# Rows of one partition side by side in HBM, and keep-warm matrix products spread behind the keys' transfers

## The chip, the cores and the metric

The kernel runs on 8 cores of one Trainium2 chip (two dies of four cores). Each core runs the same program on its own inputs, without exchange between cores. The metric is the device time of the slowest core, in microseconds (us). The engines are named as in the profile: PE is TensorE, DVE is VectorE, ACT is ScalarE, POOL is GpSimd, SP is the sync engine, which issues all transfers here.

## The reference

One transformer layer of attention and a mixture of experts, each with a norm before and behind it:

```python
x = x + layernorm(attention(layernorm(x), Wq, Wkv, null_kv, Wout))
x = x + layernorm(ffn(layernorm(x), gate_w, w1, w2, w3, sw1, sw2, sw3))
```

`x` is 2 x 1024 x 128, all float32. The attention has 16 heads of 64 for the queries and one shared head, whose keys are also its values; a learned key `null_kv` stands ahead of the 1024, and the mask is causal. The feed-forward part takes, for each token, the two best of 8 experts (hidden size 352), plus a shared expert (hidden size 192), each `silu(t @ a) * (t @ c) @ b`.

## The kernel before

**Who does what.** A core takes one of the two sequences and every fourth token of it: 256 own tokens (`x_own`) against the 1024 keys of the sequence (`x_keys`, in an order of the core's own). All matrix products of the layer are made of a rounded high part and a low remainder (`_hi`, `_lo`), so that most quantities exist twice.

**The beginning.** SP issues the transfers in one written order: `x_keys` in three parts (`KEYS_AT_A_TIME`: tiles 0 and 1, tiles 2 and 3, tiles 4 to 7, of 128 tokens each; L434), then `wide_f` (the identity, the key weights, the gate weights), a quarter of `wq`, `wide_b` (the masks), the rest of `wq`, and then the later weights: `w_up` in eight chunks, among which stand the own tokens (L442), `wout` (L443), `select`, and the down weights `sw2` and `w2` (L449).

VectorE takes statistics of the key tiles as they land (`statistics`, L1267), ScalarE the square roots (L552), and both normalize the tiles into `xn`. In VectorE's program the statistics of tiles 4 to 7 stand ahead of the scales of tiles 0 to 3, so no tile is normalized until the third part has landed. On ScalarE, the rounding of the key weights (L614), which waits for `wide_f`, and a normalized tile (L609) stand ahead of the square root of tiles 4 to 7. TensorE transposes the eight tiles (L960, two groups of four), then makes keys (L965) and the first quad's queries (L779).

**Keep-warm products.** `keep_warm(n, bank)` (L950) issues n products of 128x512 bf16 on a constant; nobody reads what they write. 24 of them stand at the start of TensorE's program, ahead of the transposes, and 3 ahead of the first maximum unit.

**Maxima and scores.** The 16 heads go in 4 quads. For each quad, 14 units (`maximum_unit`, L794) multiply queries by keys into one of three rotating banks of `misc`, and VectorE reduces each to the maxima of its rows (L1188, L1192); a unit waits for the bank that VectorE frees. Then the maxima are transposed (`turn_maxima`, L802) and VectorE spreads them as an extra row of the queries (`spread_rows`, L1213). The scores (L837, L841) follow with ScalarE's exponentials (L662, L669), and the weighted sum of values (L893). The units of quad q + 1 are made among the score steps of quad q. For the first quad the units stand alone, and among them: behind unit 5 the transposes of the keys to values (L993, L995), behind unit 6 the first transpose of maxima, behind units 9 and 10 the first two score steps. The part behind attention (projection, norm, gates, up and down products of 24 pieces) fills the time from about 78 us.

Constants of the order around the change:

```python
KEYS_AT_A_TIME = ((0, KB // 4), (KB // 4, KB // 2), (KB // 2, KB))
WARM = (24, 3, 3, 8)
...
pe.wait_ge(eps_ready, 1)
keep_warm(WARM[0], misc[:, MB - 1, :])
pe.wait_ge(wide_loaded, 16)
```

## Time and profile before

| | us |
|---|---|
| median of 3 runs (lowest, highest) | 127.59 (127.52, 129.07) |
| the profiled execution, its own time | 128.82 |
| its span, slowest core (first to last instruction) | 127.0 |
| spans of its eight cores | 123.0 to 127.0 |
| PE busy in the span | 117.0 (92%) |
| DVE, POOL, ACT busy | 91.0, 79.9, 77.6 |
| DMA moved | 8.07 MB in 6692 packets, 25.6% of 16 engines |

The profile is of one execution. Busy time of PE contains the wait of pipelined products for each other, so a busy PE is not PE at its peak. "PEclk" and "clock" give TensorE's granted clock as a share of 2.4 GHz; 0.50 is 1.2 GHz. Times of the rows below are counted from the start of a core's span. A row with "xN" holds N instructions that follow each other on its engine; the words in brackets are the idle time before it and what ended that.

### The profile page before, as it was taken

The numbers are of one execution on the slowest core, as the hardware profiler recorded it, in microseconds if no ns is written. First come the engines' busy times: TensorE is split into PE (matmuls) and PEld (weight loads), VectorE is DVE, ScalarE is ACT, GpSimd is POOL, SyncE is SP. The second block draws the span as 40 slices with busy tenths as digits, with TensorE's granted clock in tenths as the row PEclk, the third lists the DMA queues.
The fourth block names the chain that finished last, engine by engine and source line by source line (L and its number), as shares of the span: only waits on it lengthen the run. The fifth ranks groups of instructions, "written<-read, shape, count | busy, mean of one in ns | idle before, by whom it ended". The sixth has DMA issues, their size and how long they took to land.

```text
span 127.0 us, 2343 instructions; the slowest of 8 cores (123.0 to 127.0 us)
## 1 busy us (share of the span) xinstructions
PE 117.0 (92%) x788; PEld 83.9 (66%) x788; DVE 91.0 (72%) x251; ACT 77.6 (61%) x166; POOL 79.9 (63%) x82
## 2 busy tenths in 40 slices
PE   6995999899999999999999999999989999999960
PEld 2333656767775675546754665879489999988950
DVE  5528588576869868793838994786548488999923
ACT  4017894757559647236685426164859899965681
POOL 6003691097998899990999629149090699957800
PEclk9999997799999999999999999999999999999998
DMA  3899999728404070210000000000000000000001
GB/s 77 174 219 276 251 212 320 212 48 209 104 0 121 8 203 1 45 40 0 5 0 0 0 0 0 8 0 0 0 5 0 0 0 0 5 3 0 0 0 41
DMA packets 6703, 8.21 MB, mean 65 GB/s; under 512 B 412, under 2 KB 5596, under 8 KB 6692
## 3 DMA queue, kind: packets, MB, share of 16 engines
q1 hardware_dynamic: 6692, 8.07, 25.6%
q8 instruction: 6, 0.10, 0.3%
q14 instruction: 5, 0.04, 0.1%
HBM read 7.15 MB, written 0.13 MB: 57 GB/s over the span
## 4 chain that ended last, share of the span: by engine, by line
PE 60%; POOL 11%; DVE 9%; issue 7%; DMA 5%; ACT 4%; POOLq 1%; SPq 1%; DVEq 0%
PE o_ps L893 11%; POOL probs L545 11%; PE misc L794 9%; PE scores L841 8%; PE scores L837 7%; DMA xk_sb<-x_keys 5%; PE scores L1098 4%; PE misc L893 3%; PE misc L808 2%; DVE q_hi L1213 2%; PE misc L779 2%; PE scores L865 2%; PE misc L941 2%; DVE misc L1188 2%; PE scores L950 1%
## 5 line engine op out<-in xcount | busy, mean ns | idle before, releaser
L419 POOL TENSOR_TENSOR psums<-psums,probs 128x512 f32<-128x512 f32 (+6 forms) x27 | 29.9, 1108 | 9.8 <-ACT probs L669 3.5
L669 ACT ACTIVATE probs<-scores 128x512 f32<-128x512 f32 (+3 forms) x20 | 15.3, 768 | 14.7 <-PE scores L865 7.8
L545 POOL TENSOR_TENSOR probs<-probs,comb_wide 128x256 f32<-128x256 f32 x22 | 18.5, 873 | 6.6 <-ACT comb_wide L740 4.5
L1188 DVE CUSTOM_DVE_ANT_0 misc<-misc,wideb_sb 128x258 f32<-128x258 f32 (+2 forms) x32 | 14.6, 470 | 9.3 <-PE misc L794 9.2
L480 POOL TENSOR_TENSOR wu_lo<-wu_raw,wu_hi 128x752 fp32r<-128x752 f32 x8 | 14.3, 1787 | 4.4 <-ACT wu_hi L584 4.4
L837 PE MATMUL scores<-q_split,keys_both 128*128 128x512 f32 (+3 forms) x48 | 16.5, 376 | 0.0
L841 PE MATMUL scores<-q_hi,keys_both 128*128 128x512 f32 (+3 forms) x48 | 15.7, 368 | 0.7 <-DVE q_hi L1213 0.6
L1404 DVE TENSOR_TENSOR q_split<-probs,q_hi 128x256 fp32r<-128x256 f32 (+1 forms) x24 | 14.9, 643 | 1.2 <-ACT q_hi L728 1.2
L1192 DVE TENSOR_REDUCE m_part<-misc 128x1 f32<-128x384 f32 (+2 forms) x24 | 12.9, 552 | 1.0 <-PE misc L794 0.9
L794 PE MATMUL misc<-keys_both,q_split 128*128 128x258 f32 (+5 forms) x42 | 11.6, 362 | 0.6 <-DVE m_part L1188 0.6
L893 PE MATMUL o_ps<-probs,v_sb 128*64 128x256 f32 (+6 forms) x108 | 12.0, 352 | 0.0
L662 ACT ACTIVATE psums<-scores 128x512 f32<-128x512 f32 (+1 forms) x6 | 4.4, 740 | 11.6 <-PE scores L865 7.4
L728 ACT ACTIVATE q_hi<-probs 128x256 fp32r<-128x256 f32 (+1 forms) x24 | 9.6, 418 | 3.0 <-POOL probs L545 2.9
L841 PEld LDWEIGHTS scores<-q_hi,keys_both 128*128 128x128 f32 x48 | 9.4, 200 | 3.1 <-issue 1.6
L837 PEld LDWEIGHTS scores<-q_split,keys_both 128*128 128x128 f32 x48 | 9.1, 197 | 2.0 <-issue 0.8
L1098 PE MATMUL scores<-xo_hi,wu_hi 128*128 128x256 f32 (+1 forms) x46 | 9.6, 290 | 0.8 <-DVE probs L1398 0.4
L1398 DVE TENSOR_TENSOR probs<-xk_sb,scores 128x256 f32<-128x256 f32 (+1 forms) x23 | 9.2, 410 | 1.4 <-ACT xk_sb L717 1.4
L950 PE MATMUL misc<-key_scale 128*128 128x512 bf16 x27 | 9.1, 508 | 1.0 <-POOL eps_sb L469 1.0
L893 PEld LDWEIGHTS o_ps<-probs,v_sb 128*64 128x64 f32 x108 | 6.5, 136 | 4.7 <-issue 2.9
L794 PEld LDWEIGHTS misc<-keys_both,q_split 128*128 128x128 f32 x42 | 6.6, 189 | 4.3 <-issue 2.4
L717 ACT ACTIVATE xk_sb<-scores 128x256 f32<-128x256 f32 (+1 forms) x23 | 8.6, 381 | 1.1 <-DVE probs L1398 0.8
L1098 PE MATMUL scores<-xo_hi,wu_lo 128*128 128x256 f32 (+1 forms) x46 | 9.1, 279 | 0.0
(195 smaller groups left out, 261.8 us busy)
## 6 DMA issues: line engine op xcount, KB each, us to landing
wu_raw<-w_up SPq DMA_DIRECT2D x8, 376.0 KB, 6.7
q_hi<-q_split SPq DMA_DIRECT2D x3, 256.0 KB, 4.7
wout_sb<-wout SPq DMA_DIRECT2D x1, 512.0 KB, 10.5
heads_out<-select SPq DMA_DIRECT2D x1, 504.0 KB
psums<-wq SPq DMA_DIRECT2D x1, 384.0 KB, 7.6
xk_sb<-x_keys SPq DMA_DIRECT2D x2, 128.0 KB, 3.0
xk_sb<-x_keys SPq DMA_DIRECT2D x1, 256.0 KB, 6.8
wideb_sb<-wide_b SPq DMA_DIRECT2D x1, 168.5 KB, 6.5
```

The costliest lines, as they stand in the source:

```text
L419: eng.tensor_tensor(acc, acc, probs[:, step_no[s] % NPB, off:off + w], ALU.add).then_inc(summed, 1)
L480: pool.tensor_tensor(wu_lo[:, :, chunk(c)], wu_raw[:, c % NRAW, :, :], wu_hi[:, :, chunk(c)].bitcast(F32), ALU.subtract).then_inc(up_low, 1)
L545: pool.tensor_tensor(hidden[0:rows, i % NH, :], hidden[0:rows, i % NH, :], comb_wide[0:rows, gate, :], ALU.mult).then_inc(scaled, 1)
L669: done = act.activation(probs[:, step_no[s] % NPB, 0:total(parts) - first], step_cols(s)[:, first:total(parts)], ACT.Exp)
L794: mm = pe.matmul(bank[:, 0:n], queries_now[:, g * P:(g + 1) * P], k_hi[:, c0:c0 + n], start=True, stop=True)
L837: pe.matmul(dst, k_hi[:, kb * P:(kb + 1) * P], q_split[:, q % QB, cols], start=first, stop=False, skip_group_check=True)
L841: return pe.matmul(dst, k_lo[:, kb * P:(kb + 1) * P], q_hi[:, par, cols], start=False, stop=True, skip_group_check=True)
L893: mm = pe.matmul(bank[odd * DH:(odd + 1) * DH, dst], v_sb[:, kb, :], parity_of(src, odd), start=kb == 0 and (t0 == 0 or q == QUADS - 1), s ...
L1098: mm = pe.matmul(up_bank(i)[0:rows, m, :], weights[:, m, c0:c0 + rows], tokens[:], start=m == 0 and weights is wu_hi and tokens is xo_hi, ...
L1188: dve.tensor_tensor_reduce(out=bank, in0=bank, in1=maskn[:, 3 * P + 2 - n:], scale=1.0, scalar=LOWEST, op0=ALU.add, op1=ALU.max, accum_out ...
L1192: dve.tensor_reduce(part, bank, AX_X, ALU.max).then_inc(unit_max, 1)
L1404: dve.tensor_tensor(hidden_lo[0:rows, i % NHS, :], hidden[0:rows, i % NH, :], hidden_hi[0:rows, i % NHS, :].bitcast(F32), ALU.subtract).th ...
```

## The change

Three edits, in one diff. The first lays out `x_keys`, `x_own`, `wout` and `w2` on the host so that all rows that go to one partition stand side by side (`rows_together`): row p of the new array holds rows p, 128 + p, 256 + p and so on of the old one. The tiles in SBUF get the same contents as before. A partition's part of a transfer of the keys becomes one piece of 1 KB (first two transfers) or 2 KB (third) where it was two or four pieces of 512 bytes. The second edit cuts the 24 keep-warm products at the start to 16, and adds waits for the three transfers of the keys, behind which 0, 4 and 8 products stand. The third adds one keep-warm product behind each of the maximum units 4, 7 and 8 of the first quad.

```diff
-    TOK, D = x_own.shape
-    N = x_keys.shape[0]
+    TOK, D = out.shape
+    N = x_keys.shape[1] // D * P
...
-    WARM = (24, 3, 3, 8)
+    WARM = (16, 3, 3, 8)
+    WARM_LOADED, WARM_UNITS = (0, 4, 8), (4, 7, 8)
...
-                sp.dma_start(xk_sb[:, t0:t1, :], x_keys[t0 * P:t1 * P, :].rearrange("(t p) d -> p t d", p=P)
+                sp.dma_start(xk_sb[:, t0:t1, :], x_keys[:, t0 * D:t1 * D].rearrange("p (t d) -> p t d", d=D)
                              ).then_inc(loaded, 16)
...
-                    sp.dma_start(x_sb[:], x_own.rearrange("(t p) d -> p t d", p=P)).then_inc(own_loaded, 16)
-                    sp.dma_start(wout_sb[:], wout.rearrange("(p k) n -> k p n", k=P)).then_inc(wout_loaded, 16)
+                    sp.dma_start(x_sb[:], x_own.rearrange("p (t d) -> p t d", d=D)).then_inc(own_loaded, 16)
+                    sp.dma_start(wout_sb[:], wout.rearrange("k (p n) -> k p n", n=D)).then_inc(wout_loaded, 16)
...
-                    sp.dma_start(down_w[:, min(gated):max(gated) + 1, :], w2.rearrange("(i p) d -> p i d", p=P)
+                    sp.dma_start(down_w[:, min(gated):max(gated) + 1, :], w2.rearrange("p (i d) -> p i d", d=D)
                                  ).then_inc(down_loaded, 16)
...
             keep_warm(WARM[0], misc[:, MB - 1, :])
+            for loaded, n in zip(keys_loaded, WARM_LOADED):
+                pe.wait_ge(loaded, 16)
+                keep_warm(n, misc[:, MB - 1, :])
...
+                if i in WARM_UNITS:
+                    keep_warm(1, scores[:, 0, 1, :])
...
+    def rows_together(a):
+        return np.ascontiguousarray(a.reshape(-1, P, a.shape[1]).transpose(1, 0, 2).reshape(P, -1))
```

TensorE's program at the start of the kernel, before the change (`misc<-key_scale` are the keep-warm products, `scores<-wide_sb,xn` the transposes of the normalized keys):

```order
L950 MATMUL misc<-key_scale 128x512 [waits eps_ready]
L950 MATMUL misc<-key_scale 128x512 x23
L960 MATMUL scores<-wide_sb,xn 128x128 [waits norm_done,wide_loaded]
L960 MATMUL scores<-wide_sb,xn 128x128 [waits norm_done]
L960 MATMUL scores<-wide_sb,xn 128x128 [waits norm_act]
```

and the same place now:

```order
L951 MATMUL misc<-key_scale 128x512 [waits eps_ready]
L951 MATMUL misc<-key_scale 128x512 x15
L951 MATMUL misc<-key_scale 128x512 [waits keys_loaded1,keys_loaded0]
L951 MATMUL misc<-key_scale 128x512 x3
L951 MATMUL misc<-key_scale 128x512 [waits keys_loaded2]
L951 MATMUL misc<-key_scale 128x512 x7
L964 MATMUL scores<-wide_sb,xn 128x128 [waits norm_done,wide_loaded]
```

The block of 24 has become three blocks of 16, 4 and 8, 28 in all, and the last two wait for transfers; the transposes stand behind all of them as before.

TensorE's program among the maximum units of the first quad (`misc<-keys_both,q_hi`), from unit 4 on, before the change:

```order
L794 MATMUL misc<-keys_both,q_hi 128x258 [waits unit_max,kv_high]
L794 MATMUL misc<-keys_both,q_hi 128x384 [waits unit_max,kv_high]
L993 MATMUL scores<-wide_sb,kf 8x64 [waits kv_copied]
L995 MATMUL o_ps<-wide_sb,kf 128x64 x8
L794 MATMUL misc<-keys_both,q_hi 128x258 [waits unit_max,kv_high]
L802 MATMUL misc<-wide_sb,m_all 8x128 [waits unit_max,m_ready]
L794 MATMUL misc<-keys_both,q_hi 128x384 [waits unit_max,kv_high]
L794 MATMUL misc<-keys_both,q_hi 128x386 [waits unit_max,kv_high]
L794 MATMUL misc<-keys_both,q_hi 128x512 [waits rows_ready,kv_high]
L837 MATMUL scores<-q_split,keys_both 128x512 [waits q_copied,q_low]
```

and now:

```order
L795 MATMUL misc<-keys_both,q_hi 128x258 [waits unit_max,kv_high]
L951 MATMUL scores<-key_scale 128x512
L795 MATMUL misc<-keys_both,q_hi 128x384 [waits unit_max,kv_high]
L999 MATMUL scores<-wide_sb,kf 8x64 [waits kv_copied]
L1001 MATMUL o_ps<-wide_sb,kf 128x64 x8
L795 MATMUL misc<-keys_both,q_hi 128x258 [waits unit_max,kv_high]
L803 MATMUL misc<-wide_sb,m_all 8x128 [waits unit_max,m_ready]
L795 MATMUL misc<-keys_both,q_hi 128x384 [waits unit_max,kv_high]
L951 MATMUL scores<-key_scale 128x512
L795 MATMUL misc<-keys_both,q_hi 128x386 [waits unit_max,kv_high]
L951 MATMUL scores<-key_scale 128x512
L795 MATMUL misc<-keys_both,q_hi 128x512 [waits rows_ready,kv_high]
```

One product without a wait stands ahead of unit 5, one ahead of unit 8 and one ahead of unit 9. SP issues the same transfers in the same order.

## Rows read from the trace of the kernel before

**Rows 1.** Spans of cores and mean granted clock of TensorE.

```profile
core 0: 123.1 us, clock 0.994
core 1: 127.0 us, clock 0.984
...
core 3: 126.2 us, clock 0.977
...
core 5: 123.3 us, clock 0.998
```

**Rows 2.** Chain of waits of core 1: start us, length us, what.

```profile
1.74 6.81 DMA xk_sb<-x_keys
8.57 0.87 DVE stats L1267 x4
...
11.61 0.84 PE scores L960 x4
```

**Rows 3.** Core 1 in order of time: start us, us, engine, line, operation [idle before].

```profile
6.90 1.83 PEld L950 LDWEIGHTS misc<-key_scale 128*128 128x128 bf16 x9 [0.25 <-issue]
...
8.99 0.31 ACT L614 ACTIVATE wkv_hi<-wide_sb 128x128 fp32r<-128x128 f32 x1 [3.11 <-DMA wide_sb<-wide_f]
...
9.75 0.49 ACT L609 ACTIVATE xn<-xk_sb,shift,rstd 128x128 f32<-128x128 f32 x1 [0.31 <-DVE shift L1275]
...
10.15 0.28 ACT L552 ACTIVATE std<-mv,eps_sb 128x4 f32<-128x4 f32 x1
...
10.38 0.75 PE L960 MATMUL scores<-wide_sb,xn 128*128 128x128 f32 x4 [1.16 <-DVE xn L1288]
...
26.37 0.69 DVE L1213 TENSOR_TENSOR q_hi<-misc,wide_sb 8x512 fp32r<-8x512 f32 x1 [0.48 <-PE misc L802]
```

**Rows 4.** Core 5 in order of time.

```profile
5.54 0.84 DVE L1267 BATCH_NORM_STATS2 stats<-xk_sb 128x6 f32<-128x128 f32 x4
...
9.03 1.04 PE L960 MATMUL scores<-wide_sb,xn 128*128 128x128 f32 x8
...
15.31 0.41 PE L794 MATMUL misc<-keys_both,q_hi 128*128 128x384 f32 x1 [0.16 <-DVE m_part L1188]
...
18.09 0.47 PE L794 MATMUL misc<-keys_both,q_hi 128*128 128x512 f32 x1 [0.30 <-DVE q_hi L1213]
...
22.64 0.69 DVE L1213 TENSOR_TENSOR q_hi<-misc,wide_sb 8x512 fp32r<-8x512 f32 x1 [0.48 <-PE misc L802]
```

**Rows 5.** Core 0 in order of time.

```profile
9.15 0.84 PE L960 MATMUL scores<-wide_sb,xn 128*128 128x128 f32 x4 [0.20 <-DVE xn L1288]
...
22.36 0.69 DVE L1213 TENSOR_TENSOR q_hi<-misc,wide_sb 8x512 fp32r<-8x512 f32 x1 [0.48 <-PE misc L802]
```

**Rows 6.** Stretches of core 1: PE, PEld, DVE, ACT, POOL busy; PEclk, DMA share, GB/s.

```profile
20.00:21.00 1.00, 0.74 (x2) 0.64 (x3) 0.94 (x3) 0.45 (x3) 0.21 (x1) 0.76 1.05 325
21.00:22.00 1.00, 1.00 (x5) 0.87 (x4) 0.91 (x3) 0.00 (x0) 0.00 (x0) 0.50 1.08 317
```

**Rows 7.** Core 3 in order of time.

```profile
9.02 0.31 ACT L614 ACTIVATE wkv_hi<-wide_sb 128x128 fp32r<-128x128 f32 x1 [2.80 <-DMA wide_sb<-wide_f]
...
11.29 1.16 PE L960 MATMUL scores<-wide_sb,xn 128*128 128x128 f32 x4 [0.48 <-DVE xn L1288]
...
25.45 0.69 DVE L1213 TENSOR_TENSOR q_hi<-misc,wide_sb 8x512 fp32r<-8x512 f32 x1 [0.48 <-PE misc L802]
```

**Rows 8.** Stretches of core 3.

```profile
8.00:10.00 2.00, 0.00 (x0) 0.00 (x0) 1.73 (x12) 0.98 (x4) 0.00 (x0) 1.00 0.95 258
...
12.00:14.00 2.00, 2.00 (x7) 1.32 (x6) 1.38 (x2) 1.50 (x4) 0.66 (x2) 0.50 0.91 241
```

**Rows 9.** Stretch of core 5.

```profile
20.00:24.00 4.00, 3.77 (x31) 2.49 (x30) 3.45 (x9) 3.63 (x7) 2.07 (x2) 1.00 0.99 280
```

**Rows 10.** DMA queue of core 0, two stretches: packets, MB, share of 16 engines.

```profile
q1 hardware_dynamic: 527, 0.26, 57.0%
...
q1 hardware_dynamic: 594, 1.11, 97.6%
```

More of the change, by code:

```diff
@@ L82, in sandwich_layer @@
     SHID = sw2.shape[0]
-    HID = w2.shape[0] // E
+    HID = w2.shape[1] // D * P // E
     K_SCALE = float(DH) ** -0.5
@@ L1449 @@
             select[half + owner, g, np.arange(P)] = 1
+    def rows_together(a):
+        return np.ascontiguousarray(a.reshape(-1, P, a.shape[1]).transpose(1, 0, 2).reshape(P, -1))
     same = {
         "wq": np.asarray(L0_attn_Wq),
-        "wide_f": None, "wide_b": None, "wout": np.asarray(L0_attn_Wout),
+        "wide_f": None, "wide_b": None, "wout": rows_together(np.asarray(L0_attn_Wout)),
         "w_up": np.ascontiguousarray(np.stack([side_by_side(L0_ffn_sw1, L0_ffn_w1),
                                                side_by_side(L0_ffn_sw3, L0_ffn_w3)], axis=1)),
-        "sw2": np.asarray(L0_ffn_sw2), "w2": np.asarray(L0_ffn_w2).reshape(E * HID, D), "select": select,
+        "sw2": np.asarray(L0_ffn_sw2), "w2": rows_together(np.asarray(L0_ffn_w2).reshape(E * HID, D)), "select": select,
     }
@@ L1486 @@
         in_maps.append({
-            "x_own": np.ascontiguousarray(x[b, c::per]), "x_keys": x[b, order], **same,
+            "x_own": rows_together(x[b, c::per]), "x_keys": rows_together(x[b, order]), **same,
             "wide_b": wide(spans_b, [(0, np.eye(P)), (0, mask_t), (0, mask_n), (0, mask_e)], bf16),
```

## The prediction, made before the changed kernel was run

> **What bounds the kernel now.** I read four views: the span of each core, the chain of waits that ended last, the instructions in order of time of four cores for the first 27 us, and busy time with the granted clock by stretches. The time is that of the slowest core, and the eight cores do the same work, yet their spans run from about 123 to 127.0 us [rows 1]. So the question is where core 1 loses its 4 us. Take one landmark in every core: the second L1213 on VectorE, which spreads the second quad's maxima. Core 1 reaches it at 26.37, core 5 at 22.64, core 0 at 22.36, core 3 at 25.45 [rows 3, 4, 5, 7]. Span less landmark is 100.7 in core 1 (127.0 - 26.37), 100.7 in core 5 (123.3 - 22.64), 100.7 in core 0 and 100.7 in core 3 [rows 1]. Behind the landmark nothing differs, although the later weights reach the cores at different times; the whole spread is made in the first 27 us. The chain of core 1 says how it begins: 6.81 us of waiting for the keys, then the statistics L1267 at 8.57, then the second four transposes of the keys at 11.61 [rows 2].
>
> Two things make the spread. First, when the last of the three key transfers lands: the statistics of the second half start at 8.57 in core 1 and at 5.54 in core 5 [rows 2, 4]. Second, TensorE's clock. From the second transposes to the landmark core 0 needs 22.36 - 9.15 = 13.21 us [rows 5], core 1 26.37 - 11.61 = 14.76 [rows 2, 3], core 3 25.45 - 11.29 = 14.16 [rows 7]. Core 1 was granted 0.76 and then 0.50 of full speed, that is 1.2 of 2.4 GHz, from late in its 20th microsecond [rows 6]; core 3 had 0.50 between 12 and 14 [rows 8]. So the low clock costs 1.55 us in core 1 and 0.95 in core 3. What came before the falls: in core 3 TensorE did nothing at all from 8 to 10 us, because its 24 keep-warm products had ended and the keys weren't there [rows 8]; in core 1 it was in the chain of maximum units, where short products wait for VectorE (0.16 us before one and 0.30 before another in core 5, at the same place) [rows 4].
>
> **The change, part by part.**
>
> *Keep-warm products ahead of the keys.* 24 become 16, then 4 behind the second key transfer and 8 behind the third, 28 in all. At full clock one takes (1.83 - 0.10) / 8 = 0.216 us [rows 3]. In a core whose keys come late, the 8 start when the third transfer lands and need 8 x 0.216 = 1.73 us. The first transpose starts 10.38 - 8.57 = 1.81 us behind the statistics [rows 2, 3], so they fit with 0.08 to spare and cost nothing there; what hides them is VectorE's statistics and ScalarE's square root. If that cover were gone they would cost up to 1.73. In a core whose keys come early TensorE itself is the limit: core 5 had its keys at 5.54 but began to transpose at 9.03, at the end of its 24 products [rows 4]. Four more cost it 4 x 0.216 = 0.86 us. What the 8 buy is that TensorE has no idle stretch just before the transposes; the idle stretch lies between the first 20 and the third landing instead, and is shorter by what the 8 take.
>
> *Three products behind units 4, 7 and 8 of the maxima.* They add 3 x 0.216 = 0.65 us of work in the stretch before core 1's fall. The first stands ahead of a unit that waited 0.16 us, the other two ahead of one that waited 0.30 [rows 4]. What doesn't fit is 0.05 and 0.13; I take 0.15 in all (bounds 0, if VectorE is the limit anyway, and 0.65). Queued behind them is the first score step, which ScalarE's exponentials wait for; those are late by the same 0.15.
>
> *Does the clock then hold?* The falls came in 2 places in the cores shown, and work is added at both. Core 5 and core 0 went through both at full clock with the old gaps, core 5 at 1.00 from 20 to 24 too [rows 9], so the margin is small and a product per gap should be enough. I take the 1.55 us as gained in full (bounds 0 and 1.55).
>
> *Keys of one partition together.* The same bytes, in rows of 1 and 2 KB instead of 512 bytes: 384 packets for 1024. Here the trace of before has no such packets of keys. Core 0 moved 527 packets of the keys, 0.26 MB, from 1.5 to 3.0 us in 57.0% of 16 engines: 0.57 x 24 us / 527 = 26 ns each, 53 ns per KB. From 20 to 24 us the larger packets of other weights took 0.976 x 64 us / 1.11 MB = 56 ns per KB [rows 10]. So per byte nothing is sure to be won, and the lower bound is 0. But the DMA engines were only 57% busy while the keys flowed, so the transfer isn't bound by bytes alone, and in core 1 the last of it landed 3 us behind core 5's, for the same bytes. Fewer packets leave fewer to be held up. The upper bound is 3.0 us, core 5's landing. I take 1.0, nearer to the lower bound because the wide rows of other tensors travel in the same queue and were held up too.
>
> The Trainium skill, DMA: Bandwidth & Descriptors, Specifications, gives 512 bytes as the smallest transfer at line rate, and its section Why small descriptors are slow (HBM only) charges some 3 cycles per packet beside one cycle for 32 bytes. That speaks against this part of the change: an estimate from it is 76 cycles for four packets of 512 bytes and 67 for one of 2048, 12% of the keys' time, 0.2 us, and core 1's sum would be 125.4 and not 124.6.
>
> *Own tokens, output weights, gated down weights.* They are waited for well behind the landmark, where the eight cores agree to 0.1 us whatever their transfers did; I cost them at nothing, and had they no cover the three would be worth less than 1 us.
>
> *What is late next.* `wide_f`, unchanged and queued behind the keys, stands ahead of ScalarE's rounding of the key weights, and behind that on ScalarE is the square root that the second half of the keys needs. In core 3 the rounding began at 9.02 having waited 2.80 us for it [rows 7]. From its start the way to the second transposes holds at least the rounding, 0.31, and a normalized tile, 0.49, both on ScalarE ahead of the square root L552, and from that 11.61 - 10.15 = 1.46 [rows 2, 3]: 2.26 us, so 11.3. That is when core 3 transposed anyway.
>
> **The sum.** Core 1: 127.0 - 1.55 (clock) - 1.0 (keys) + 0.15 (three products) = 124.6. Core 5: 123.3 + 0.86 + 0.15 = 124.3. That is a floor for any core whose products start slowly, as core 5's did, whose 24 ran until 9.03 (24 x 0.216 would be 5.2 us): earlier keys can't help it. The profiled execution took 128.82, which is 1.8 more than its span, and its span would give 126.4. But the median of before is 127.59, 1.2 lower; less the same 1.8 its slowest core needs some 125.8, so its keys came earlier, or its clock fell less, and only 125.8 - 124.3 = 1.5 lie above the floor. I take 124.3 + 1.8 = 126.1, 1.2% below the median.
>
> **The rivals.**
> 1. *The keys or `wide_f` land as late as before, the clock holds.* For it: the row per byte above and the shared queue. Against: 1.5 to 3 us between cores for the same bytes. Core 1 then has 127.0 - 1.55 + 0.15 = 125.6, core 3 about 11.3 + 13.2 + 0.15 + 100.7 = 125.4; with 1.8 that is 127.2 to 127.4 beside 128.82, and 126.2 to 126.9 beside the median. 27%.
> 2. *The low clock stays in one late core,* as the falls differ from core to core and a product of 0.2 us may miss them. 127.0 - 1.0 + 0.15 = 126.2, or 0.85 less: 126.8 from the median. 8%.
> 3. *More than forecast:* all the cores' first products are at full clock early, so that the 28 products end before 9.2, and the keys are in by 7. Then spans are about 7 + 117.1 = 124.1 or less at the slowest and down to 123.3, core 0's kind: 124.6 to 125.1. 12%.
> 4. *Slower.* The mechanism: bigger packets hold an engine longer, so one engine that stalls delays more of the keys; TensorE, through its 20 products, idles until they land, the clock falls as in core 3, and the 8 products then run at half speed, ahead of the transposes, 1.7 us longer. With the clock held a core's span is its landing plus 125.6 - 8.57 = 117.1, so it decides at a landing of 10; there the time is that of before, and with the fall and the 8 slow products 2 to 3 us more, 130.1. For it is the idle stretch of core 3; against it, no core had its keys later than 8.57. 5%.
>
> **How the numbers follow.** The forecast has 48%, at 125.0 to 126.9; the rivals 27, 8, 12 and 5%. About 2% is what a measurement of this kernel tells from no change: 125.04 and 130.14. Below the first lie most of rival 3 and a little of the forecast, 17%; above the second the worse part of rival 4, 4%; between, 79%. The range of 8 in 10 reaches from 124.7 (rival 3) to 127.3 (rivals 1 and 2 beside a profile like this one).
>
> **What the changed profile would show.** Right: no stretch at 0.50 ahead of the last microseconds in any core; span less landmark still 100.7 or so; the statistics of the second half at 7.6 or before in the slowest core; the transposes right behind the eight products; the unit after 8 late by 0.1 to 0.2. Wrong: a stretch at 0.50 between 10 and 24 us in any core (the clock step); third landings still near 8.5 (the keys step); landings early but ScalarE waiting for `wide_f` until 9 (rival 1); first transposes beyond 10.1 in cores with early keys (the floor is higher than I say); or a tail other than 100.7, which would mean that the other three layouts matter.

## The result, and the profile after

| | before | changed |
|---|---|---|
| median, us (lowest to highest, runs) | 127.98 (127.52 to 129.07, 4) | 125.91 (125.87 to 125.95, 4) |
| the profiled execution, its own time | 128.82 | 125.95 |
| its span, slowest core | 127.0 | 124.2 |
| spans of its eight cores | 123.0 to 127.0 | 122.7 to 124.2 |
| DMA packets, share of 16 engines | 6692, 25.6% | 4452, 24.1% |

The ratio is 0.985, interval 0.981 to 0.988: faster by 1.5%, with the whole interval below 1. The prediction was 126.1 us. The runs of before in this comparison had a median of 127.98; in the three later comparisons it was 129.17, 128.58 and 127.88. So each run below goes with its own comparison. The changed kernel's runs lie much closer together than those of before. One further execution of the changed kernel, in a later comparison, took 137.87 us with two cores at a mean granted clock of 0.83; this slow execution is left out of every number here.

Spans by core of the changed kernel, to be read beside [rows 1]:

```profile
core 0: 124.2 us, clock 0.995
core 1: 123.8 us, clock 0.993
...
core 3: 123.8 us, clock 0.992
...
core 5: 122.7 us, clock 0.988
```

Core 1 fell from 127.0 to 123.8 and core 3 from 126.2 to 123.8; now core 0 is the slowest. Core 0 in order of time (start us, us, engine, line, operation, idle before; lines have moved by up to six, so that the statistics L1267 are L1273, the transposes L960 are L964, the landmark L1213 is L1219 and the keep-warm products are L951):

```profile
0.98 9.09 PE L951 MATMUL misc<-key_scale 128*128 128x512 bf16 x28 [0.98 <-POOL eps_sb L470]
6.59 0.87 DVE L1273 BATCH_NORM_STATS2 stats<-xk_sb 128x6 f32<-128x128 f32 x4 [1.55 <-DMA xk_sb<-x_keys]
7.54 0.31 ACT L615 ACTIVATE wkv_hi<-wide_sb 128x128 fp32r<-128x128 f32 x1 [2.17 <-DMA wide_sb<-wide_f]
9.90 1.04 PE L964 MATMUL scores<-wide_sb,xn 128*128 128x128 f32 x8
23.52 0.69 DVE L1219 TENSOR_TENSOR q_hi<-misc,wide_sb 8x512 fp32r<-8x512 f32 x1 [0.48 <-PE misc L803]
```

All eight transposes stand in one row with no idle time before it, right behind the 28 products. In all eight cores they start so, between 8.34 and 9.90, and in seven of them TensorE never waits for a normalized key, as it did for 0.48 before core 1's second four [rows 2, 3]. The exception is core 4, the one whose products ended first. There the weight load for the second four waits 0.37, and the eight take 1.58 instead of 1.04:

```profile
9.07 0.65 PEld L964 LDWEIGHTS scores<-wide_sb,xn 128*128 128x128 f32 x4 [0.37 <-DVE xn L1294]
```

Core 0's landmark is at 23.52 and 124.2 - 23.52 = 100.7, the tail of before. Core 1, the slowest of before:

```profile
4.96 0.84 DVE L1273 BATCH_NORM_STATS2 stats<-xk_sb 128x6 f32<-128x128 f32 x4
9.47 1.04 PE L964 MATMUL scores<-wide_sb,xn 128*128 128x128 f32 x8
23.09 0.69 DVE L1219 TENSOR_TENSOR q_hi<-misc,wide_sb 8x512 fp32r<-8x512 f32 x1 [0.48 <-PE misc L803]
```

Its keys were there by 4.96 at the latest, where before they were not until 8.57. Its stretches (PE, PEld, DVE, ACT, POOL busy with counts; granted clock, DMA share, GB/s) are to be read beside [rows 6], of the same core, and [rows 8], the same times in core 3:

```profile
8.00:10.00 2.00, 2.00 (x13) 1.22 (x12) 0.90 (x4) 0.52 (x2) 0.72 (x1) 1.00 1.02 289
12.00:14.00 2.00, 2.00 (x13) 1.29 (x12) 0.79 (x2) 1.57 (x4) 1.82 (x2) 1.00 1.07 234
20.00:21.00 1.00, 1.00 (x10) 0.77 (x7) 0.73 (x4) 0.78 (x2) 0.00 (x0) 1.00 0.95 366
21.00:22.00 1.00, 0.79 (x4) 0.52 (x4) 1.00 (x5) 1.00 (x3) 0.00 (x0) 1.00 0.75 301
```

The clock is 1.00 where core 1 had 0.76 and 0.50, and where core 3 had 0.50. No core shows 0.50 anywhere from the rise at the start until its last microseconds. The queue of core 0 from 1.5 to 3.0 us, to be read beside the first row of [rows 10]:

```profile
q1 hardware_dynamic: 274, 0.26, 67.5%
```

The same 0.26 MB in half the packets, but they kept the engines busy for longer: 0.675 x 24 us / 0.26 MB is 62 ns per KB, where it was 53. That alone is no gain; how the keys still come earlier is the subject of the second group of experiments.

### The profile page after: what moved, and what is told of

Read it like the earlier page. It is cut to its first block, busy times and chain, and to the rows that moved or that the text cites. A ratio compares the mean times of both kernels' runs of the same rounds, so it can differ in the third digit from the quotient of the medians.

```text
span 124.2 us, 2357 instructions; the slowest of 8 cores (122.7 to 124.2 us)
## 1 busy us (share of the span) xinstructions
PE 116.0 (93%) x795; PEld 83.2 (67%) x795; DVE 90.8 (73%) x251; ACT 77.4 (62%) x166; POOL 80.0 (64%) x82
## 3 DMA queue, kind: packets, MB, share of 16 engines
q1 hardware_dynamic: 4452, 8.07, 24.1%
## 4 chain that ended last, share of the span: by engine, by line
PE 70%; POOL 12%; issue 6%; DVE 5%; ACT 4%; POOLq 1%; DVEq 0%
PE o_ps L894 12%; POOL probs L546 12%; PE misc L795 10%; PE misc L951 8%; PE scores L842 8%; PE scores L838 7%; PE scores L1104 4%; PE misc L894 3%; PE misc L809 2%; PE misc L780 2%; PE scores L951 2%; DVE q_hi L1219 2%; PE misc L942 2%; PE scores L866 2%; PE misc L803 1%
## 5 line engine op out<-in xcount | busy, mean ns | idle before, releaser
L838 PE MATMUL scores<-q_split,keys_both 128*128 128x512 f32 (+3 forms) x48 | 15.9, 363 | 0.0
L842 PE MATMUL scores<-q_hi,keys_both 128*128 128x512 f32 (+3 forms) x48 | 15.1, 353 | 0.7 <-DVE q_hi L1219 0.6
L842 PEld LDWEIGHTS scores<-q_hi,keys_both 128*128 128x128 f32 x48 | 8.9, 188 | 3.0 <-issue 1.6
L951 PE MATMUL misc<-key_scale 128*128 128x512 bf16 x31 | 9.9, 491 | 1.0 <-POOL eps_sb L470 1.0
L838 PEld LDWEIGHTS scores<-q_split,keys_both 128*128 128x128 f32 x48 | 8.6, 188 | 2.0 <-issue 0.8
```

Source lines behind the costliest of these rows:

```text
L838: pe.matmul(dst, k_hi[:, kb * P:(kb + 1) * P], q_split[:, q % QB, cols], start=first, stop=False, skip_group_check=True)
L842: return pe.matmul(dst, k_lo[:, kb * P:(kb + 1) * P], q_hi[:, par, cols], start=False, stop=True, skip_group_check=True)
L951: pe.matmul(bank.rearrange("p (j n) -> p j n", j=CH // P), some, some.unsqueeze(1).broadcast_to([P, CH // P, P]), start=True, stop=True, s ...
```

## Two limits, and what was in doubt

The profile after suggests this theory: a core's span is the later of two chains. By the keys, it is the start of the second half's statistics plus 117.0 (core 1 of before gives 127.0 - 1.55 - 8.57 = 116.9, the slowest core of the kernel with the products alone, below, 125.5 - 8.48 = 117.0). By TensorE's own products, it is the start of the transposes plus 124.2 - 9.90 = 114.3. The low clock adds 1.55 to either if it falls among the units. With the profiles of all the runs below, 14 in all with eight cores each, the later of the two sums meets the span within 0.3 us in every core whose clock held, except for two cores of the kernel with eight fewer products. Four things were open: which edit brings what, whether the clock is held by the three products or by those behind the keys, why the keys land earlier, and which of the two limits sets the time now. "Landing" below is the start of the statistics of the keys' second half, over the eight cores of the profiled execution; there is one profile for each kernel.

## Experiments: the parts, and the clock

**The layouts alone.** All four new layouts; 24 products ahead of the keys, none behind units 4, 7 and 8.

```diff
-    WARM = (16, 3, 3, 8)
-    WARM_LOADED, WARM_UNITS = (0, 4, 8), (4, 7, 8)
+    WARM = (24, 3, 3, 8)
+    WARM_LOADED, WARM_UNITS = (0, 0, 0), ()
...
-            for loaded, n in zip(keys_loaded, WARM_LOADED):
-                pe.wait_ge(loaded, 16)
-                keep_warm(n, misc[:, MB - 1, :])
```

> The four layouts alone; the 24 products stand in one block as before, no waits, none among the maximum units. My theory (earlier keys and a held clock are two separate gains): the statistics of the second half start by 6.7 us in every core, no core idles long ahead of the transposes, so no low clock at 10 to 14 us; but with the old gaps among the units some core is still granted 0.50 somewhere from 17 to 24 us and pays 1.55 us for it. Slowest core at most 123.3 + 1.55 = 124.9, time about 126.5. Rival A (the layout is the whole gain, the clock held because the keys came): no core at 0.50 before the end, 24 products end 0.86 earlier than 28, so spans of at most 123.3 and a time of 125.1, below the full change's 125.9. Rival B (the products are the whole gain): 128.0, as before.

**The products alone.** The changed products, all four tensors in their old layout.

> The moved and added products alone, all layouts as before. My theory: the third part of the keys lands as late as before, its statistics up to 8.6 us; the clock holds in all cores; a late core's span is its start of the statistics plus 117.0, so 125.6 at 8.57 and a time of 127.4 in a run with keys as late as the profiled one, 126.5 to 127 otherwise. Rival A (layout is the whole gain): 128.0, with a stretch at 0.50 in some core. Rival B (products are the whole gain): 125.9 with all spans below 124.3. Rival C (a core idles from the end of its first 20 products until the keys, and the clock falls there): 0.50 in a stretch at 10 to 14 us, and 128 or above.

**No products behind units 4, 7 and 8.**

```diff
-    WARM_LOADED, WARM_UNITS = (0, 4, 8), (4, 7, 8)
+    WARM_LOADED, WARM_UNITS = (0, 4, 8), ()
```

> The full change without the three products behind units 4, 7 and 8. My theory: they hold the clock among the units, so without them one or two cores are granted 0.50 for some 3 us from 17 to 24 us and end 1.55 us later; where that is a core whose products start slowly the slowest span is 124.2 + 1.5 = 125.7 and the time 127.4, otherwise 126 to 126.9. Rival (the clock holds without them, since the blocks behind the keys already keep TensorE busy): no core at 0.50, time 125.9, the three products being worth nothing either way.

**All 28 in one block,** ahead of the keys and with no wait for them; the three behind the units stay.

```diff
-    WARM = (16, 3, 3, 8)
-    WARM_LOADED, WARM_UNITS = (0, 4, 8), (4, 7, 8)
+    WARM = (28, 3, 3, 8)
+    WARM_LOADED, WARM_UNITS = (0, 0, 0), (4, 7, 8)
...
-            for loaded, n in zip(keys_loaded, WARM_LOADED):
-                pe.wait_ge(loaded, 16)
-                keep_warm(n, misc[:, MB - 1, :])
```

> The full change, but the 28 products stand in one block without waits for the keys. In the profile of the full change TensorE never stood idle between its blocks in a core: the 28 products end between 8.4 and 10.1 and the transposes follow at once. My theory: the waits change nothing now, 125.9 within 0.2, spans 122.7 to 124.2. Rival (the waits hold the clock by placing work late): a stretch at 0.50 between 10 and 14 us in some core and a time over 126.5.

| run (before: 129.17) | median us | ratio, interval | mean landing | latest |
|---|---|---|---|---|
| layouts alone | 126.87 | 0.985, 0.980 to 0.990 | 5.9 | 6.7 |
| products alone | 127.11 | 0.986, 0.981 to 0.991 | 7.2 | 8.5 |
| no products behind the units | 126.41 | 0.981, 0.976 to 0.986 | 6.1 | 6.8 |
| 28 in one block | 126.11 | 0.978, 0.973 to 0.983 | 6.1 | 7.6 |

Each edit alone gives two thirds to three quarters of the whole, and the sum of both (2.3 + 2.1) is more than the whole (3.1, by the block of 28), as it must be when they shorten two chains of which the later counts. Core 0, the slowest of the kernel with the products alone:

```profile
0.98 6.22 PE L951 MATMUL misc<-key_scale 128*128 128x512 bf16 x20 [0.98 <-POOL eps_sb L470]
8.48 0.87 DVE L1273 BATCH_NORM_STATS2 stats<-xk_sb 128x6 f32<-128x128 f32 x4 [2.57 <-DMA xk_sb<-x_keys]
8.50 1.90 PE L951 MATMUL misc<-key_scale 128*128 128x512 bf16 x8 [1.31 <-DMA xk_sb<-x_keys]
10.30 0.75 PE L964 MATMUL scores<-wide_sb,xn 128*128 128x128 f32 x4
```

The keys land as late as in core 1 of before, the clock holds, and the span is 8.48 + 117.0 = 125.5. The eight products fill the 1.82 us between the statistics and the first transpose and cost nothing there.

Without the three products behind the units, two of the eight cores lose the clock. Core 2, from 18 to 20 us, and its transposes and landmark:

```profile
18.00:20.00 2.00, 2.00 (x9) 1.66 (x8) 1.13 (x3) 0.00 (x0) 0.00 (x0) 0.50 1.11 403
```

```profile
8.41 1.04 PE L964 MATMUL scores<-wide_sb,xn 128*128 128x128 f32 x8
23.59 0.69 DVE L1219 TENSOR_TENSOR q_hi<-misc,wide_sb 8x512 fp32r<-8x512 f32 x1 [0.48 <-PE misc L803]
```

and core 5 of the same execution, which kept it:

```profile
9.01 1.07 PE L964 MATMUL scores<-wide_sb,xn 128*128 128x128 f32 x8
22.62 0.69 DVE L1219 TENSOR_TENSOR q_hi<-misc,wide_sb 8x512 fp32r<-8x512 f32 x1 [0.48 <-PE misc L803]
```

From the transposes to the landmark core 2 needs 15.18 and core 5 13.61: the low clock costs 1.57 (1.56 in core 7), the 1.55 of core 1 before. Both cores that fell had begun early, so this is no matter of late keys.

The executions without a profile say more, by the mean granted clock of each core over the whole execution. In the profiles of before and of this kernel the cores that fell have a mean of 0.977 to 0.984, and in all profiles the others have 0.988 or more. By that sign some core fell in five of this kernel's six executions (0.982 to 0.984), and none in any execution of the block of 28, of the changed kernel or of the products alone (0.988 or more in every core).

The 28 products in one block give the time of the changed kernel, with no stretch at 0.50 in the profile: it is the three products behind the units that hold the clock at this place, and the waits for the transfers change nothing that can be measured there. But in that run the last keys landed by 7.58 and TensorE stood idle ahead of the transposes for at most 0.41. Whether one block would also do with keys as late as 8.5, where the kernel with the products alone had the waits, no run tests. The layouts alone took 126.8 to 127.2 in six of eight executions and 125.4 and 126.0 in the other two. The profiled one is the lowest and shows no low clock. In each of the six the slowest core has a mean granted clock of 0.979 to 0.982, so it fell in them; at which place the mean doesn't say, and no trace shows it.

## Experiments: why the keys land earlier

**The changed kernel once more,** as the comparison for the next three.

> The full change once more, as the measure for the others on the same chip. All theories: 125.9 to 126.1, no core granted 0.50 before its last microseconds, spans below 124.4, TensorE's 28 products followed at once by the transposes in most cores.

**The keys' rows together, but with gaps.** The 512-byte rows of a partition stand in one region of 8 KB, each followed by 512 unused bytes, so that the keys travel in 1,024 packets of 512 bytes, as before the change.

```diff
-                sp.dma_start(xk_sb[:, t0:t1, :], x_keys[:, t0 * D:t1 * D].rearrange("p (t d) -> p t d", d=D)
+                sp.dma_start(xk_sb[:, t0:t1, :], x_keys[:, 2 * t0 * D:2 * t1 * D].rearrange("p (t two d) -> p t two d", two=2, d=D)[:, :, 0, :]
```

> The full change, but in HBM each 512 bytes of keys are followed by 512 unused ones: a partition's rows still lie in one region, yet the transfers are made of 1024 packets of 512 bytes, as before the change. Theory packets (fewer, larger packets bring the keys earlier): the statistics of the second half start as late as before the change in some core, up to 8.1 to 8.6 us, slowest span 125.1 to 125.6, time 126.9 to 127.3, like the products alone. Theory place (rows of a partition being neighbours in HBM brings them earlier): they start by 6.8 us in every core, time 125.9 to 126.1.

**The new layout for the keys alone;** own tokens, output weights and gated down weights as before the change.

> The full change with the new layout for the keys alone; own tokens, output weights and gated down weights are laid out as before. My theory (these three are waited for far behind and cost nothing): 125.9 to 126.1, span less landmark 100.7. Rival (their 256, 1024 and 704 packets crowd the queue when the maxima and scores of the first quad need other transfers): the tail grows and the time is above 126.4.

**The opposite of the gaps,** run later: the old order of rows, each at the start of its own 4,096 bytes.

```diff
-                sp.dma_start(xk_sb[:, t0:t1, :], x_keys[:, t0 * D:t1 * D].rearrange("p (t d) -> p t d", d=D)
+                sp.dma_start(xk_sb[:, t0:t1, :], x_keys[t0 * P:t1 * P, 0:D].rearrange("(t p) d -> p t d", p=P)
...
-            "x_own": rows_together(x[b, c::per]), "x_keys": rows_together(x[b, order]), **same,
+            "x_own": rows_together(x[b, c::per]), "x_keys": np.ascontiguousarray(np.pad(x[b, order], ((0, 0), (0, 7 * D)))), **same,
```

> The keys' rows in the order of before (one row of each partition after the other), but every row of 512 bytes at the start of a 4,096-byte stretch of its own, so that a transfer of one tile reads 128 rows spread over 512 KB instead of one block of 64 KB. Packets are those of before, 1,024 of 512 bytes. The rest is the changed kernel. Theory A, what counts is that the rows of one partition are neighbours: they are not here, so the statistics of the keys' second half begin as in the kernels with the old rows (7.06 and 7.23 us as a mean over the cores, 8.5 in the latest), and the time is that of the products alone, 126.8 to 127.3. Theory B, what counts is that a transfer doesn't read one solid block: the second half begins at 5.8 to 6.3 as a mean, as with the new rows, and the time is 125.8 to 126.1.

| run | median us | ratio, interval | mean landing | latest |
|---|---|---|---|---|
| the changed kernel again (before: 128.58) | 126.02 | 0.980, 0.977 to 0.982 | 6.1 | 7.4 |
| rows together with gaps (128.58) | 125.94 | 0.979, 0.976 to 0.981 | 6.1 | 6.8 |
| keys' layout alone (128.58) | 126.09 | 0.980, 0.978 to 0.983 | 6.0 | 7.5 |
| old order, spread rows (127.88) | 126.25 | 0.987, 0.984 to 0.990 | 6.8 | 7.8 |

The packets are not the cause. With gaps the keys take as many packets of the same size as in the kernel before, and they land as early as in the changed kernel. The latest core with gaps:

```profile
6.01 0.49 DVE L1273 BATCH_NORM_STATS2 stats<-xk_sb 128x6 f32<-128x128 f32 x2 [1.77 <-DMA xk_sb<-x_keys]
6.83 0.84 DVE L1273 BATCH_NORM_STATS2 stats<-xk_sb 128x6 f32<-128x128 f32 x4
```

What is left is where the rows stand in HBM: in the old order, one row of a partition is 64 KB behind the other; in both fast forms, 512 or 1,024 bytes. The eleven profiles with rows together, those of the next section among them, have mean landings of 5.7 to 6.2, the two with the old order 7.1 and 7.2. For where the time goes, here is core 0 between 4 and 6 us, first of the kernel with the products alone and so the old order, then with the gaps:

```profile
4.00:6.00 2.00, 2.00 (x10) 0.87 (x9) 1.10 (x8) 0.06 (x1) 0.00 (x0) 1.00 0.98 125
```

```profile
4.00:6.00 2.00, 2.00 (x9) 0.86 (x8) 0.43 (x3) 0.00 (x0) 0.00 (x0) 1.00 0.84 178
```

In this core the engines are busier in the slow form, 0.98 beside 0.84, and move 125 GB/s instead of 178. As means over the eight cores it is 155 and 124 GB/s in the two kernels with the old order, 195 and 179 in the two executions of the changed one, 187 with gaps. But over all eleven profiles with rows together the means reach from 147 to 208, so this rate goes with the order only roughly; the landing is what separates the two. With spread rows the rate is 142, and the landing of 6.8 lies between those with rows together and with the old order. Its slowest core was bound by it:

```profile
7.84 0.87 DVE L1273 BATCH_NORM_STATS2 stats<-xk_sb 128x6 f32<-128x128 f32 x4 [2.79 <-DMA xk_sb<-x_keys]
```

So this run didn't decide as it was meant to. To spread the rows may help a little, neighbourhood does more. The layouts also differ in the distance between neighbouring partitions: 512 bytes in the old order, 4 KB in the new one and with spread rows, 8 KB with gaps. No run separates this from the distance within a partition, and how the memory comes to either stays open. That the place of rows and not only their size can set the rate is also found in the Trainium skill, DMA: Bandwidth & Descriptors, Latency and other measured facts, which reports copies at half rate when the rows of neighbouring partitions were some large powers of two apart. In no run here do neighbouring partitions stand so far apart, so this kernel says nothing for or against its figures.

The keys' layout alone gives the time of the changed kernel (126.09 beside 126.02): the other three new layouts are worth nothing here.

## Experiments: which limit is next

**Four more products behind the third transfer,** 32 in all, and **four fewer,** 24 in all.

```diff
-    WARM_LOADED, WARM_UNITS = (0, 4, 8), (4, 7, 8)
+    WARM_LOADED, WARM_UNITS = (0, 4, 12), (4, 7, 8)
```

> The changed kernel with 12 instead of 8 products behind the third key transfer. Theory A, the products themselves now set the end (the transposes waited for nothing but them on all cores): four at 0.215 us each put 0.86 on the slowest core, 126.6 to 126.9. Theory B, the keys' arrival still sets the end in the slowest core and the products lie beside it: 125.9 to 126.2.

```diff
-    WARM_LOADED, WARM_UNITS = (0, 4, 8), (4, 7, 8)
+    WARM_LOADED, WARM_UNITS = (0, 4, 4), (4, 7, 8)
```

> The changed kernel with 4 instead of 8 products behind the third key transfer, 24 in all. Theory A, both limits lie close together: the products' limit falls by 0.86 to a span of 123.3, but a core whose keys come at 7.4 (the latest that the changed kernel showed in one of its executions) ends at 7.4 + 116.9 = 124.3, so the time lies between 125.2 and 126.1 and varies more from execution to execution than that of the changed kernel. Theory B, only the products count: 125.0 to 125.2, every time. Theory C, the shorter cover lets TensorE idle in a core with late keys and its clock falls again: some executions at 127 or above.

**Eight fewer:** 16, and 4 behind the third transfer; this ran with the changed kernel and the gaps.

```diff
-    WARM_LOADED, WARM_UNITS = (0, 4, 8), (4, 7, 8)
+    WARM_LOADED, WARM_UNITS = (0, 0, 4), (4, 7, 8)
```

> The full change with 16, 0 and 4 products behind the three waits in place of 16, 4 and 8. In the full change the 28 products set when the transposes start in seven of eight cores. My theory: the limit moves from the products to the keys; a core whose products start slowly ends 8 x 0.216 = 1.7 us earlier until its keys bound it at their statistics' start plus 117.0, which is 123.6 for a start at 6.6; slowest span 123.0 to 123.7, time 124.9 to 125.4. Rival (eight fewer products leave TensorE idle ahead of the transposes and the clock falls): 0.50 in a stretch from 9 to 14 us in some core, which costs 1.0 to 1.5 us, time 126 or above.

**Four fewer, and the third transfer in two halves.**

```diff
-    WARM_LOADED, WARM_UNITS = (0, 4, 8), (4, 7, 8)
+    WARM_LOADED, WARM_UNITS = (0, 0, 4, 4), (4, 7, 8)
...
-    KEYS_AT_A_TIME = ((0, KB // 4), (KB // 4, KB // 2), (KB // 2, KB))
+    KEYS_AT_A_TIME = ((0, KB // 4), (KB // 4, KB // 2), (KB // 2, 3 * KB // 4), (3 * KB // 4, KB))
...
-            done = statistics(2)
+            statistics(2)
+            done = statistics(3)
```

> As the run with four fewer products, 24 in all, and the keys' third transfer made as two of two rows (1,024 bytes) a partition each, so that the statistics of the first two rows can run while the last two are on the way. Theory A, both limits lie close together: a core with late keys gains the 0.42 us of two of its four statistics, where the first part lands that much ahead, and the time is 0.2 to 0.4 under that with the transfer in one piece, 125.0 to 125.8. Theory B, both parts land together since they are held up together: no difference to the transfer in one piece. One more transfer to issue costs under 0.1 us, since the queue's later ones have slack.

| run | products | median us (lowest to highest) | ratio, interval | limit of the profile's slowest core |
|---|---|---|---|---|
| four more (before: 127.88) | 32 | 126.84 (126.31 to 126.87) | 0.991, 0.988 to 0.994 | products |
| four fewer (127.88) | 24 | 125.34 (125.13 to 125.81) | 0.981, 0.978 to 0.984 | keys |
| eight fewer (128.58) | 20 | 126.38 (125.62 to 127.25) | 0.982, 0.978 to 0.987 | keys; in three other executions the clock |
| four fewer, in halves (127.88) | 24 | 125.08 (125.04 to 125.19) | 0.978, 0.976 to 0.981 | both |

With four more the slowest core is 6:

```profile
7.11 0.87 DVE L1273 BATCH_NORM_STATS2 stats<-xk_sb 128x6 f32<-128x128 f32 x4 [2.08 <-DMA xk_sb<-x_keys]
10.79 1.04 PE L964 MATMUL scores<-wide_sb,xn 128*128 128x128 f32 x8
```

The transposes start at 10.79, 0.89 behind core 0's of the changed kernel, the span is 10.79 + 114.3 = 125.1, and the time rose by 0.9. The products' limit is real. With four fewer it is core 5:

```profile
6.92 0.87 DVE L1273 BATCH_NORM_STATS2 stats<-xk_sb 128x6 f32<-128x128 f32 x4 [1.88 <-DMA xk_sb<-x_keys]
8.74 0.75 PE L964 MATMUL scores<-wide_sb,xn 128*128 128x128 f32 x4 [0.44 <-DVE xn L1294]
```

TensorE waits again, and the span is 6.92 + 117.0 = 123.9. So the changed kernel's 28 products lie a little above what the keys ask for. Eight fewer was expected to gain and didn't (126.38 beside the changed kernel's 126.02 in the same comparison). Core 4, its slowest:

```profile
0.98 5.25 PE L951 MATMUL misc<-key_scale 128*128 128x512 bf16 x16 [0.98 <-POOL eps_sb L470]
7.26 0.87 DVE L1273 BATCH_NORM_STATS2 stats<-xk_sb 128x6 f32<-128x128 f32 x4 [2.23 <-DMA xk_sb<-x_keys]
9.08 0.75 PE L964 MATMUL scores<-wide_sb,xn 128*128 128x128 f32 x4 [0.68 <-DVE xn L1294]
```

The landing of 7.26 gives 124.3, as much as the products had taken, and I had reckoned with landings of 6.6 at the latest. That accounts for the profiled execution, 126.13. The three executions above it took 126.63, 126.66 and 127.25, and in each the slowest core has a mean granted clock of 0.978 to 0.980. In every other kernel with the three products behind the units (those have 24 products or more ahead of the transposes) no core is under 0.988 in any execution. So with eight fewer the clock falls again in half of the executions, as the rival of the expectation had it. Core 4's TensorE stood idle for 1.15 ahead of its last four products and for 0.68 ahead of the transposes, and kept its clock; where the others lost theirs no trace shows.

Halving the last transfer is meant to lower the keys' limit while 24 products lower the other. Its slowest core was 4, where both limits meet (6.43 + 117.0 and 9.10 + 114.3 are both 123.4, its span):

```profile
6.43 0.84 DVE L1273 BATCH_NORM_STATS2 stats<-xk_sb 128x6 f32<-128x128 f32 x4
9.10 1.19 PE L964 MATMUL scores<-wide_sb,xn 128*128 128x128 f32 x8
```

and core 0 shows what the halves can do, for there the last two rows came after the first two were done:

```profile
4.95 0.45 DVE L1273 BATCH_NORM_STATS2 stats<-xk_sb 128x6 f32<-128x128 f32 x2
5.92 0.49 DVE L1273 BATCH_NORM_STATS2 stats<-xk_sb 128x6 f32<-128x128 f32 x2 [0.51 <-DMA xk_sb<-x_keys]
```

But core 0's products were its limit (8.14 + 114.3 = 122.4), and in the three slowest cores, 4, 6 and 7, the four statistics follow each other without a gap. So the profile doesn't show the halves at work where they would count; that the gain over one piece comes from them, and not from landings that happened to be earlier, is argued and not shown.

At 125.08 this version beats both kernels: 2.2% under the kernel before in its own comparison. It is 0.26 under the kernel with the transfer in one piece, whose runs overlap with it in part (125.13 is its lowest, 125.19 the highest here), and 0.8 to 0.9 under the 125.9 to 126.0 of the changed kernel, which was not in this comparison.

## Why the prediction was right, and which of its steps missed

*The landmark and the tail:* right. The span less the landmark is 100.7 in the changed kernel too, so everything was decided in the first 24 us, as the prediction had it.

*The clock:* right, and in full. The price was 1.55; with the three products taken away it was 1.57 and 1.56. At the first place, among the units, they alone do it. At the second, ahead of the transposes [rows 8], the prediction counted on the products behind the keys. With the new layout they aren't needed, as the block of 28 shows, whose keys came by 7.58; with keys as late as 8.48 the kernel with the products alone held its clock, but no run had such keys without the waits.

*Four more products, the floor of 124.3:* right. It measured 124.2, and four further ones cost 0.89 against the 0.86 reckoned for four, though between two executions whose first products are slow for different times. This step carries the forecast: whatever the keys did, the slowest core could not go below it, and 126.1 was 124.3 + 1.8.

*Three products behind the units, 0.15:* a term that was mis-sized. From the transposes to the landmark core 5 took 22.64 - 9.03 = 13.61 before [rows 4], core 0 takes 23.52 - 9.90 = 13.62 now. They cost 0.01. In core 0 the units behind two of them no longer show the waits of 0.16 and 0.30 for VectorE that the prediction named [rows 4], so the products took up idle time.

*The keys, 1.0:* this step failed, in its reason and in part in its size. "Fewer packets leave fewer to be held up" is not what happens: 1,024 packets of 512 bytes with the rows together are as fast as 384 larger ones. What sets the landing is where the rows stand in HBM, as far as the runs go. The landing of core 1 came 3.6 earlier; as a mean over the cores it was 7.06 before and 5.84 after, and the latest core went from 8.57 to between 6.6 and 7.6 in the kernels with rows together and the third transfer in one piece. For the slowest core that is 1.0 to 2.0 where 1.0 was taken. Core 1's sum of 124.6 was by that too high, and the time still came out because the floor was only 0.3 below. But the forecast did need keys that land by about 124.3 - 117.0 = 7.3 in the slowest core, and with the keys as late as before the time was 127.1, the prediction's first rival. That the layout brought this, for a reason other than the one given, was luck.

*The rule against the change:* the Trainium skill, DMA: Bandwidth & Descriptors, Why small descriptors are slow (HBM only), charges a fixed few cycles per packet, from which the prediction estimated 0.2 us for the keys. The runs show no such gain and can't rule it out either: the packets' time per KB rose from 53 to 62 ns between 1.5 and 3.0 us, and the kernel with 512-byte packets took 125.94 beside 126.02, but core 2's landing alone was 6.09 in one profile of the changed kernel and 7.37 in the other, so 0.2 us of the keys can't be seen. The new layout brought 1.2 us in the mean landing, six times that, so the 125.4 that the rule gave core 1 was too high.

*The other three layouts, nothing:* right. *`wide_f` as what is late next:* right in kind, too high in size. In the changed kernel it binds no core. With eight fewer products it does in core 1, whose keys had landed by 5.23: ScalarE waited for `wide_f` until 6.99, the first transposes waited for it too, and the span, 122.8, lies 0.6 above 5.23 + 117.0:

```profile
6.99 0.31 ACT L615 ACTIVATE wkv_hi<-wide_sb 128x128 fp32r<-128x128 f32 x1 [1.62 <-DMA wide_sb<-wide_f]
...
8.75 0.84 PE L964 MATMUL scores<-wide_sb,xn 128*128 128x128 f32 x4 [0.42 <-DVE xn L1294]
```

From the rounding to the second transposes it is 1.76, where the prediction had 2.26. That core was not the slowest.

*The median as a yardstick:* the prediction leaned on 127.59. The same kernel gave medians of 127.88 to 129.17 later, since its keys and its clock fall out differently each time (the slowest core's mean granted clock was 0.969 to 0.984). That the forecast sat 1.2% below the median and the result 1.5% below is that, not a better or worse mechanism.

## What to carry to other kernels

When equal cores end at different times, find a landmark behind which they all need the same, and read each core up to there; here it parts two limits whose later one counts, and an edit to one of them is worth only what the other leaves. After the edit ask which limit binds in the slowest core and move the other with it: four products fewer took some 0.6 us off and made the time vary, and with the last transfer in two halves it was 0.3 less still and steadier, though the profile doesn't show that the halves did it. And look at the granted clock of every execution, not only of the one with a profile: with eight fewer products only the others show the fall. Lastly, rows that travel together to one partition should stand near each other in memory when many cores load at once at the start; try that before counting packets.

## What was not expected of the hardware

The same keys in packets of the same size landed at 7.06 and 7.23 us in the mean with the rows of a partition 64 KB apart, and at 6.13 with them 1 KB apart. Between 4 and 6 us the cores moved 155 and 124 GB/s in the mean with a DMA share of 0.83, and 187 with 0.92. The place of rows in memory, not the packet, made the difference.

The products at the start don't cost a fixed time. Twenty-eight of them took 7.53 us in one core and 9.09 in another of the same execution. They start 0.43 apart at first, twice the 0.216 of full clock, so they ran at the lower of the two levels, 1.2 GHz, until a moment that differs between the cores by about 3 us (the granted clock has no earlier record there, and its column reads 1.00 throughout). The weight loads show it, first core 4, then core 0: the loads that stand 0.43 apart end in a long group at full pace, which starts at 3.51 in one and at 6.88 in the other:

```profile
3.51 4.49 PEld L951 LDWEIGHTS misc<-key_scale 128*128 128x128 bf16 x21 [0.28 <-issue]
```

```profile
6.88 2.69 PEld L951 LDWEIGHTS misc<-key_scale 128*128 128x128 bf16 x13 [0.23 <-issue]
```

The Trainium skill, TensorE: Matmul & The Clock Gate, Part 1, says that the number of slow products at a kernel's start varies from run to run; the traces agree, as core 0's 28 took 9.09 in this profile and 7.62 in that of the changed kernel once more. In this profile that variation, up to 1.56 us between cores, decides which core is the slowest; in the other the slowest core was bound by its keys, at 7.37.

The clock fell in two cores that had begun to transpose at 8.41 and 8.63, earlier than their neighbours, and not in the late ones; before the change it fell there in cores 1 and 7, which had begun late, at 10.38 and 9.79. So an early or a late start is no sign. What lay ahead of the fall was the same chain of maximum units with waits of 0.16 and 0.31 us for VectorE between the products; three products of 0.2 us in it were enough, in every profile that had them, to keep 2.4 GHz.
